# Rows multiplied by half of the first weight before they are gathered, in a four-layer graph network

## What was changed

Ahead of the first pass each normalised block is turned and multiplied by the lower half of the weight, and the table holds these products. The pass then adds straight onto `X`. A block's own product with the upper half (and the bias row) is made inside the pass, one block in each of the first 98 iterations. `dense(0)` becomes a plain normalisation. The segment rows for the fourth layer are made in a new pause after iteration 8, their stores are issued after iteration 12. The first normalisation works on `X` loaded in two parts, with its chunks scaled and rectified in one VectorE instruction. Transposes of the step lists are evicted four at a time. The bias at the kernel's end is added on VectorE instead of GpSimd. The edge products use two PSUM banks instead of four.

```diff
+            def turn_first(j):
+                c, blocks = FOURS[j]
+                pe.wait_ge(ln_scl, c + 1)
+                if j >= 2:
+                    pe.wait_ge(row_tc, j - 1)
+                for n, b in enumerate(blocks):
+                    last = pe.transpose(PS[0:D, j % 2, n * P:(n + 1) * P], H[:, b, :], ident[:, :])
+                last.then_inc(row_tr, 1)
+            def project_first(j):
...
+                for n, b in enumerate(blocks):
+                    last = pe.matmul(PS[:, 2 + j % 2, n * D:(n + 1) * D], hT[:, j % 2, n * P:(n + 1) * P], w0[0:D, 1, :], start=True, stop=True)
+                last.then_inc(row_mm, 1)
...
+                def turn_own(b):
+                    pe.wait_ge(d_st, b + 1)
+                    pe.transpose(PS[0:D, 6, 0:P], own_stage, ident[:, :]).then_inc(d_tr, 1)
+                def project_own(b):
+                    pe.wait_ge(d_tc, b + 1)
+                    pe.matmul(PS[:, 7, 0:D], own_turned, w0[:, 0, :], start=True, stop=True).then_inc(d_m1, 1)
...
-                    pipelined(pe, (0, edge_products), (0, sum_tile), pauses=PAUSES(order_blocks, order_tiles, order_steps))
+                    pipelined(pe, (0, edge_products), (0, sum_tile), pauses=PAUSES(static_rows, order_blocks, order_tiles, order_steps),
+                              jobs=((4, turn_own), (10, project_own)))
...
+                def copy_own(b):
+                    dve.wait_ge(d_tr, b + 5)
+                    dve.tensor_copy(own_turned[0:D, :], PS[0:D, 6, 0:P]).then_inc(d_tc, 1)
+                def add_own(b):
+                    x = one(X, b)
+                    dve.wait_ge(d_m1, b + 1)
+                    dve.wait_ge(added, b * RING + (add_base + OWN_ADD + 1))
+                    dve.tensor_tensor(x, x, PS[:, 7, 0:D], ALU.add).then_inc(d_po, 1)
+                    dve.wait_ge(d_po, b + 1)
...
-                acc, W = ((A, D), (A, D), (A2, 2 * D))[L]
+                acc, W = ((X, D), (A, D), (A2, 2 * D))[L]
...
-                    dve.memset(acc, 0.0).then_inc(added, 1)
+                    dve.sem_inc(added, 1)
...
-            return [(24 * (i + 1), fn) for i, fn in enumerate(fns)]
+            return [(i, fn) for i, fn in zip((8, 24, 48, 72), fns)]
...
-            dve.wait_ge(s_stat, 16 * 8)
             steps(0)
-            dense(0)
+            norm(1)
+            dve.wait_ge(s_stat, 16 * 8)
...
+            def norm(n, extra={}):
+                lagged(CH, (0, lambda c: mean(n, c)), (0, lambda c: centre(n, c)), (1, lambda c: variance(n, c)),
+                       (2, lambda c: inverse(n, c)), (2, lambda c: scale(n, c)), extra=extra)
...
-            for c in range(CH):
-                pool.wait_ge(end_mix, (c + 1) * DU)
-                pool.tensor_tensor(H[:, cut(c), :], H[:, cut(c), :], bias_row[:, :].unsqueeze(1).broadcast_to([P, DU, D]), ALU.add)\
-                    .then_inc(end_bias, 1)
...
-                dve.wait_ge(end_bias, c + 1)
+                link(dve.tensor_tensor(A3[:, cut(c), 0:D], A3[:, cut(c), 0:D], bias_row[:, :].unsqueeze(1).broadcast_to([P, DU, D]), ALU.add))
+                dve.wait_ge(end_mix, (c + 1) * DU)
```

More of the change, by code:

```diff
@@ L32 @@
 SQ = 5
+TURN_AT = 5
+OWN_ADD = 13
 SLOTS = (32, 32, 16, 64)
@@ L116, in build @@
         M0 = TR + 7 * SW + 64
-        t1_row, slot64_row = (R[0:1, M0 + i * SW:M0 + (i + 1) * SW].bitcast(I32) for i in range(2))
+        slot64_row = R[0:1, 0:SW].bitcast(I32)
         last_row = R[0:1, TR:TR + SW]
@@ L215, in build @@
         s_in = sem("inputs_loaded")
+        s_xin = [sem(f"features_loaded{i}") for i in range(2)]
         s_w = sem("weights_loaded")
@@ L229, in build @@
         ln_sq, ln_dev = sem("norm_squares"), sem("norm_deviation")
-        bn_col, bn_sq, bn_rel, bn_back, bn_x = (sem(f"batchnorm_{n}") for n in ("columns", "squares", "relu", "turned", "residual"))
+        bn_dve, bn_act, bn_back = (sem(f"batchnorm_{n}") for n in ("columns_then_residual", "squares_then_relu", "turned"))
+        row_tr, row_tc, row_mm, row_ev = (sem(f"first_rows_{n}") for n in ("turned", "turned_copied", "product", "evicted"))
+        rows_ev = sem("step_rows_evicted")
         order_v, order_p = sem("order_vectors_ready"), sem("order_products_ready")
@@ L234, in build @@
         s_bnp = sem("bn_summed")
-        tab_ready = [sem(f"table_values{i}") for i in range(3)]
+        tab2_ready = sem("table_values2")
         tab_wr = [sem(f"table_written{i}") for i in range(4)]
@@ L339, in squares, with first_rows @@
                 return A[:, cut(c), :]
+            at = M0 + 4 * P + c % 2 * 16 * D
+            return R[:, at:at + DU * D].rearrange("p (b f) -> p b f", f=D)
+        def first_rows(c):
             return gathered[:, c % 2 * DU * D:(c % 2 + 1) * DU * D].rearrange("p (b f) -> p b f", f=D)
+        FOURS = [(c, range(b, min(b + 4, (c + 1) * DU))) for c in range(CH) for b in range(c * DU, (c + 1) * DU, 4)]
+        SETS = [range(i, min(i + 4, SCH)) for i in range(0, SCH, 4)]
         def cut(c):
@@ L370, in chunk_loop, with pipelined @@
                 fn(CH - 1)
-        def pipelined(eng, *stages, load=None, pauses=()):
+        def pipelined(eng, *stages, load=None, pauses=(), jobs=()):
             top = max(s[0] for s in stages)
@@ L391, in pipelined @@
                 issue(0, i, STEPS)
+            assert NB < ITERS - 1
             first = 0
-            for last, pause in [*pauses, (ITERS - 1, None)]:
+            for last, pause in sorted([*pauses, (NB, None), (ITERS - 1, None)], key=lambda p: p[0]):
                 with eng.Fori(first, last) as g:
@@ L396, in pipelined @@
                         issue(g, top + j, STEPS)
+                        for at, fn in jobs:
+                            if at == j and last <= NB:
+                                fn(g)
                 if pause is not None:
@@ L481, in _ @@
             sp.dma_start(b1c[:, :], b1.rearrange("(n a) -> n a", a=1)).then_inc(s_w, 16)
-            for t, s in ((w0[D:D + 1, 1, :], b0), (w2[D:D + 1, :], b2), (w3[D:D + 1, :], b3)):
+            for t, s in ((w2[D:D + 1, :], b2), (w3[D:D + 1, :], b3)):
                 sp.dma_start(t, s.rearrange("(a n) -> a n", a=1)).then_inc(s_w, 16)
@@ L486, in _ @@
             sp.dma_start(bias_row[:, :], bias4.rearrange("(a n) -> a n", a=1).broadcast_to([P, D])).then_inc(s_w, 16)
+            sp.wait_ge(wq_zero, 1)
+            for i in range(4):
+                sp.dma_start(wquad[i * DE:(i + 1) * DE, i * D:(i + 1) * D], We).then_inc(s_w, 16)
             sp.wait_ge(s_rows, 1)
@@ L522, in follow_tiles, with first_table @@
                 tile_loop(sp, L, body)
+            def first_table(c):
+                sp.wait_ge(row_ev, sum(1 for d, _ in FOURS if d <= c))
+                if c:
+                    sp.wait_ge(tab_wr[0], 16 * c)
+                sp.dma_start(tab[0].rearrange("(b p) f -> p b f", p=P)[:, c * DU:(c + 1) * DU, :], first_rows(c)).then_inc(tab_wr[0], 16)
+            for c in range(TURN_AT):
+                first_table(c)
+            sp.wait_ge(src_c, len(SETS))
+            sp.dma_start(idx_dram, idx).then_inc(s_idx, 16)
+            sp.wait_ge(s_idx, 16)
             for L in range(4):
@@ L536, in _ @@
                     stage_indices(idx2_dram if L == 2 else idx_dram, h, h * HALF)
-                if L < 3:
+                if L == 0:
+                    for c in range(TURN_AT, CH):
+                        first_table(c)
+                elif L < 3:
                     for c in range(CH):
-                        sp.wait_ge(tab_ready[L], c + 1)
+                        if L == 1:
+                            sp.wait_ge(ln_scl, CH + c + 1)
+                        else:
+                            sp.wait_ge(tab2_ready, c + 1)
                         sp.dma_start(tab[L].rearrange("(b p) f -> p b f", p=P)[:, c * DU:(c + 1) * DU, :],
-                                     (H, H, A2)[L][:, c * DU:(c + 1) * DU, :]).then_inc(tab_wr[L], 16)
+                                     (H, A2)[L - 1][:, c * DU:(c + 1) * DU, :]).then_inc(tab_wr[L], 16)
                 if L == 1:
@@ L645, in _, with turn_sets @@
[L645 to L652, removed]
+            def turn_sets(rows, banks, signal, wait=None):
+                for k, cols in enumerate(SETS):
+                    for n, i in enumerate(cols):
+                        last = pe.transpose(PS[:, banks[k], n * P:(n + 1) * P], rows(i), ident[:, :])
+                    last.then_inc(signal, 1)
@@ new lines, in turn_first @@
+            def turn_first(j):
[7 more added lines that the diff above has]
+            def project_first(j):
+                c, blocks = FOURS[j]
+                pe.wait_ge(row_tc, j + 1)
+                if j >= 2:
+                    pe.wait_ge(row_ev, j - 1)
+                for n, b in enumerate(blocks):
+                    last = pe.matmul(PS[:, 2 + j % 2, n * D:(n + 1) * D], hT[:, j % 2, n * P:(n + 1) * P], w0[0:D, 1, :], start=True, stop=True)
+                last.then_inc(row_mm, 1)
```

(165 more changed lines are left out.)

196 lines of the change are left out of this document (58 added, 138 removed).

## The computation

```python
h = relu(layernorm(x))
agg = segment_sum(h[src] * edge_weight[:, None], dst, N)
x = x + concatenate([h, agg], axis=-1) @ mlp_w.T + mlp_b     # layer 0
h = relu(layernorm(x))
msg = relu(h[src] + edge_attr @ We + be)                      # layer 1
...                                                           # then MLP, batch norm
...                                                           # layer 2: softmax aggregation, layer 3: attention
```

## Baseline

| | us |
|---|---|
| median of 3 runs | 8494.91 (8492.05 to 8496.46) |
| the profiled execution's own time | 8499.16 |
| its span in the trace | 8497.3 |
| GpSimd busy | 6028.4 (71%) |
| TensorE busy | 5622.4 (66%) |
| VectorE busy | 5198.8 (61%) |
| ScalarE busy | 1762.3 (21%) |

### Its profile

One profiled execution on the slowest core, in us unless ns is written; L12 is line 12 of the kernel. 1 busy time (PEld: TensorE's weight loads), 2 busy tenths in 40 slices (PEclk: granted clock), 3 DMA queues, 4 the chain that ended last, 5 costly groups with the idle time before them and its releaser, 6 DMA issues.

```text
span 8497.3 us, 181176 instructions
## 1 busy us (share of the span) xinstructions
PE 5622.4 (66%) x18689; PEld 4096.4 (48%) x18690; DVE 5198.8 (61%) x20463; ACT 1762.3 (21%) x7141; POOL 6028.4 (71%) x6313
## 2 busy tenths in 40 slices
PE   3777777677765565665645666666665777777775
PEld 2445454445544444444434554555443555555554
DVE  5555555655666666666665555555555676676767
ACT  1000000000322222222240111111113333333334
POOL 4777777777277777777617777777775777777775
PEclk6555555655555555555566666656665555555555
DMA  5434333333233333333312333333332333333322
GB/s 105 98 92 99 94 97 94 95 94 93 60 82 81 81 82 81 82 82 81 72 55 80 82 82 82 82 82 82 82 81 60 70 71 70 71 70 70 71 70 62
DMA packets 977981, 682.57 MB, mean 80 GB/s; under 512 B 749182, under 2 KB 849742, under 8 KB 977677
## 3 DMA queue, kind: packets, MB, share of 16 engines
q0 software_dynamic: 226320, 388.68, 19.7%
q10 hardware_dynamic: 579188, 256.12, 11.6%
q1 hardware_dynamic: 172168, 35.17, 2.3%
HBM read 564.19 MB, written 115.11 MB: 80 GB/s over the span
## 4 chain that ended last, share of the span: by engine, by line
POOL 52%; issue 26%; PE 7%; DVE 6%; DMA 4%; DVEq 2%; POOLq 1%; ACTq 1%; ACT 1%; SPq 0%
POOL gathered_rows L596 42%; POOL R L596 10%; PE PS L716 2%; DMA gathered_rows<-table,staged_index 2%; PE PS L771 1%; DMA R<-table,staged_index 1%; PE PS L704 1%; PE PS L672 0%; PE PS L687 0%; DVEq L1302 0%; DVEq L1310 0%; PE PS L680 0%; POOLq L594 0%; DVE ln_mean L1192 0%; DVE ln_rstd L1204 0%
## 5 line engine op out<-in xcount | busy, mean ns | idle before, releaser
L596 POOL DMA_INDIRECT gathered_rows<-table,staged_index x4689 | 4467.9, 953 | 1827.6 <-issue 1395.5
L716 PE MATMUL PS<-gathered_rows,work 128*128 x6656 | 2099.3, 467 | 1228.9 <-DVE work L1322 530.7
L716 PEld LDWEIGHTS PS<-gathered_rows,work 128*128 128x128 f32 x6656 | 1589.5, 299 | 2009.5 <-issue 1985.7
L1345 DVE TENSOR_TENSOR R<-R,PS 128x96 f32 (+1 forms) x4992 | 1435.0, 287 | 1171.9 <-PE PS L716 1047.7
L596 POOL DMA_INDIRECT R<-table,staged_index x1563 | 1486.2, 951 | 523.1 <-issue 465.4
L716 PE MATMUL PS<-work 128*128 128x96 f32 x3328 | 1169.7, 474 | 801.7 <-ACT work L981 793.3
L716 PEld LDWEIGHTS PS<-work 128*128 128x128 f32 x3328 | 833.6, 311 | 1137.9 <-ACT work L981 1087.9
L771 PE MATMUL PS<-gathered_rows,work 128*128 128x98 f32 x3328 | 1175.6, 471 | 275.2 <-ACT gathered_rows L1110 143.3
L1322 DVE TENSOR_SCALAR work<-iota,dst_in_block 128x128 f32<-128x128 f32 x3328 | 998.3, 300 | 400.1 <-issue 390.0
L771 PEld LDWEIGHTS PS<-gathered_rows,work 128*128 128x128 f32 x3328 | 852.4, 317 | 433.6 <-ACT gathered_rows L1110 231.6
L1337 DVE TENSOR_TENSOR work<-gathered_rows,R 128x96 f32<-128x96 f32 x1664 | 434.1, 261 | 663.7 <-ACTq L922 652.4
(11 more groups left out here) (361 smaller groups left out, 3721.5 us busy)
## 6 DMA issues: line engine op xcount, KB each, us to landing
edge_products<-R ACTq DMA_DIRECT2D x416, 192.0 KB
R<-edge_products ACTq DMA_DIRECT2D x1664, 48.0 KB
gathered_rows<-table,staged_index POOLq DMA_INDIRECT x4689
R<-dst_rows_of_step ACTq DMA_DIRECT2D x208, 256.0 KB
R<-in_eaT ACTq DMA_DIRECT2D x416, 64.0 KB
R<-table,staged_index POOLq DMA_INDIRECT x1563
staged_index<-src_of_tile SPq DMA_DIRECT2D x588, 4.0 KB
table<-R SPq DMA_DIRECT2D x14, 672.0 KB, 4.3
```

The lines of the kernel that those rows point to most:

```text
L596: pool.indirect_dma_start(ering[L][:, k % SLOTS[L], 0:W], None, tab[L], bass.IndirectOffsetOnAxis(ap=ib[:, k % COLS:k % COLS + 1], axis=0) ...
L716: pe.matmul(PS[:, k % 4, 0:W], sel[:, k % 4, :], rhs, start=True, stop=True).then_inc(summed[L], 1)
L1345: dve.tensor_tensor(ab, ab, PS[:, k % 4, 0:W], ALU.add).then_inc(added, 1)
```

## Expected

The prediction took GpSimd's gather every 1.25 us to bound the first pass. Its terms, 97 - 10 + 8 - 5 + 5 = 95 us, gave about 8,398 us; with 3 us for the clock it predicted 8,395 us, between 8,362 and 8,420 us.

## Measured

New time over old: 0.9844, so faster.

The changed kernel takes 8361.5 us (median of 4 runs, 8356.5 to 8366.0) against 8494.2 us before (4 runs): a ratio of 0.9844, 95% interval 0.9827 to 0.9861.

The account below looks back on a forecast made before the run.

Parts of the forecast that it names:

- 97 us: Between first and second pass: the 166 us stage shrinks to 66 to 70 us, saving about 97 us.
- the room: First pass: TensorE, busy 337 of 450 us, and VectorE, busy 249, can absorb the block work at GpSimd's pace.
- The forecast slower way: First pass: in-order queues wait for each other, 1.33 instead of 1.25 us a step, about 8,520 us; slower by over 0.2%: 0.03.
- The step that wanted to give 5 us of that back for the segment rows: First pass: segment rows in a pause at iteration 8 return about 5 us of the 8.5 us gained from clearing.
- The step that failed: Before the first gather: 98 blocks cost 88 us of TensorE, table complete near 137 instead of 126 us, 10 us lost.
- what it allowed for a faster clock: At the start: part of the block work may run at the higher TensorE clock, counted as 3 us.
- forecast 5 us: Kernel end: dropping the 3.0 us wait for GpSimd's bias, against seven more VectorE additions, gains an estimated 5 us.

## Looking back

### Why the prediction was right in direction and too small

**The main cause: work moved from a gap in which GpSimd stood still into a pass that GpSimd paces.** The prediction put this at 97 us. The gap between the last gather of the first pass and the first of the second fell from 165.0 to 63.8 us, 101 us of the 143 us between the two traces. With each block's own product alone put back between the passes, that gap grew to 137.2 us and the kernel took 8430.4 us, 69 us more. The remaining 28 us of the gap go with the aggregated half, whose products are no longer made there at all, and with the order of products and normalisation; they were not told apart. What is left in the gap is the last steps' work (10 us), 47 us of normalisation and a store of 6 us, as forecast.

**The pass kept its pace.** The prediction said that about 1 us of TensorE and 0.6 us of VectorE per 20 us fit in the room. TensorE is busy 354.5 instead of 337.1 us per 450 us, VectorE 260.3 instead of 248.5 us, which is 0.8 and 0.5 us per 20 us, and the gathers still come every 1.25 us. The forecast slower way, 1.33 us a step, did not come. The clearing of the accumulator had stretched one gather of the kernel before by 8.5 us:

```profile
161.71 9.44 POOL L596 DMA_INDIRECT gathered_rows<-table,staged_index  x1 [0.30 <-issue]
```

It is gone, and the pass is 8.5 us shorter. The step that wanted to give 5 us of that back for the segment rows was wrong: with the rows ahead of the pass again it was 1962.8 us long against 1962.5 us, where passes with the same work differed by up to 3.4 us.

**The step that failed is the start.** The prediction had 98 blocks at 0.3 us for a transpose and 0.6 us for a product, 88 us of TensorE from 43 us on, all of it on the path, hence a first gather at 137 us, 10 us later than before (7 us with what it allowed for a faster clock). It came at 111.3 us, 15.3 us earlier than before. Four things were off:

- No row gives 0.3 and 0.6 us. The price of a block was 0.63 us even at the lower clock (1.65 us for four products and 0.85 us for four transposes in the chain of waits). The records of the products overlap: eight of them, of 0.42 us on average, take 1.65 us and not 3.4 us.
- The clock rose to its upper level of 2.4 GHz at about 71 us; a block then took 0.33 us (0.86 and 0.44 us for four). The transposes and products ended at about 102.5 us, 40 us after their start. The prediction allowed 3 us for this. The Trainium skill, "TensorE: Matmul & The Clock Gate", Part 1, says that the array runs at 1.2 GHz until it has been kept busy and at 2.4 GHz after; by that rule a dense stream runs at the upper level. The trace agrees on both levels (0.50 and 1.00 granted), but not on the rule as a forecast: with every product made twice a dense stream stayed at 0.50 until about 92 us, in two traces with the start unchanged until about 80 us, and in the stage put back between the passes TensorE was busy 51.4 of 54 us at 0.50 throughout. There the measurement decides.
- The products do not start at 43 us but at 62 us, since VectorE makes the step lists and the first chunks first. They then overlap with the normalisation, and the first five chunks are stored meanwhile. With the products left out altogether the first gather came at 107.0 us, so they cost the path 4.3 us here, and 6 to 7 us against the two traces in which the clock rose at 80 us and the first gather came at 113.4 and 114.0 us.
- The segment rows were counted only as a cost to the pass. At their old place ahead of it they delay the first gather: with them put back it came at 120.6 us, 9.3 us later (6.6 us later than 114.0 us). A store of one word per step, 6.5 KB in 10.85 us, ran beside the last chunk of the table, whose landing went to 12.1 us from 4.05 us; that the one holds up the other is inferred from this, as the store was not moved alone. In the kernel before that store took 14.46 us, beside the table's. The Trainium skill, "DMA: Bandwidth & Descriptors", "Rules for kernel authors", says that a non-contiguous last dimension becomes one descriptor for each element. The trace of the kernel before agrees: from 105 to 122 us that queue moved 1,682 packets with 0.01 MB in all, for 1,664 words.

Of the earlier first gather about 10 us are left for the other changes at the start (15.3 us and the 4.3 us of the products, less the 9.3 us of the segment rows), which were not told apart: the first chunk's mean begins at 50.0 us and not at 56.6 us, and the table's stores begin at 71.6 us. Before, all seven were issued after the last statistics, from 98.3 us on:

```profile
L541 SPq DMA_DIRECT2D table<-R x7: 377/2109/10432, 98.3 to 109.8; - x7
...
DMA to landing us min/median/max: 3.9/7.3/16.0
```

**The end was the second miss.** The prediction saw only the wait of 3.0 us for GpSimd's first bias addition and forecast 5 us. The end became 12.1 us shorter. Beside GpSimd's seven additions (3.66 us each) VectorE's instructions on a chunk had taken 1.96 to 2.73 us on average instead of 1.55 us, as two groups of the kernel before show:

```profile
L1700 DVE TENSOR_TENSOR R<-R 128x1344 f32<-128x1344 f32 x7 | 19.1, 2726 | 5.5 <-POOL R L601 5.3
...
L1704 DVE TENSOR_TENSOR X<-X,R 128x1344 f32<-128x1344 f32 x7 | 13.4, 1955 | 0.0
```

With the bias put back on GpSimd alone the end grew by 10.1 us, and these averages came back. The Trainium skill, "SBUF — State Buffer", "SBUF: two separate sides", says that the two engines share one pair of ports by an exclusive lock for a whole instruction when VectorE has two inputs in SBUF and GpSimd reads SBUF. The longest VectorE instruction took 4.38 us, 2.8 us more than alone, and GpSimd's shortest addition 3.02 us, which agrees with a wait for the lock.

**What is not the change's.** The gap between the second and third pass, whose work is the same, fell from 204.5 to 198.6 us in the two traces. Its granted TensorE clock was 0.67 and 0.70. With the own products put back between the passes, and with the bias back on GpSimd, it was 206.4 and 206.5 us at 0.65; with the segment rows ahead of the first pass, with the products at the start left out, and with them doubled, 199.7 to 200.6 us at 0.69 to 0.70. So about 6 us of the 142.7 us between the two traces go with the clock, and are part of the reason why the medians differ by less, 132.7 us. All that lies from the second pass's first gather to the fourth pass's last one took 6135.5 us before, 6130.0 us after and 6132 to 6147 us in the experiments, none of which edits it.

The terms of the forecast added up to 98 us, which from 8494.9 us makes 8,396.9 us; its sum took 8,398 us for its first 95 us, where 8,399.9 us comes out. The traces give 142.7 us: 4.2 us more in the gap, 22.3 us more at the start (a gain of 15.3 instead of a loss of 7), 5.5 us more in the pass, 7.1 us more at the end, and 5.6 us in the later passes and gaps. The forecast of the gap also read the last gather one too early, at 2096.4 us and not at 2097.61 us, which is 1.2 us. A range that ended at 8,362 us left no room for a start that gains.

### What to carry to other kernels

Where one engine paces a long loop, find the stages in which that engine stands still: small per-block work taken from there into the loop's room can be gained in full, here 69 us for 98 blocks. Price TensorE from the chain of waits, per group of instructions, and at both clock levels, not from the sum of the records' means. Before charging a moved piece only at its new place, ask what it held up at its old one: a store of single words beside the last bulk store, and GpSimd's vector work beside VectorE's, went with 7 to 10 us each that the busy times summed over the kernel did not name. And before a difference of a few us is put down to a change, see how much the same piece differs between traces in which it was left alone.

### What the runs showed of the hardware that was not expected

- With the same instructions and a dense stream of transposes and products from 62 us on, TensorE's clock rose at about 71 us in one trace and at about 80 us in two others. With each product doubled it rose at about 92 us. What decides it stays open.
- 6.5 KB stored in single words took 10.85 us. A 672 KB store beside it took 12.1 us to land, against 3.8 to 5.1 us in the five traces without it.
- A VectorE addition of 128 x 1344 elements grew from 1.55 to 4.38 us beside GpSimd's additions.
- TensorE stayed at the lower clock for a whole stage of 69 us in which it was busy 51.4 of the first 54 us.
